# Reordered engine queues in an AdaLN transformer block: query tiles, probability copies, gate rows and a root

### Which function is being tuned?

```python
mod = (silu(c) @ wmod).reshape(2, 6, 1, 512)
sa, ca, ga, sb, cb, gb = (mod[:, i] for i in range(6))
ga = (2 * (ga >= 0) - 1) * maximum(abs(ga), 0.25)      # gb the same
h = layernorm(x) * (1 + ca) + sa
q, k, v = split(conv3(h) + conv_b, 3)                  # 512 -> 3 x 128, width-3 convolution
qh, kh, vh = q @ wq + bq, k @ wk + bk, v @ wv + bv     # 16 heads of 64, blocks of 128 tokens
o = softmax(causal(qh / 8 @ kh.T)) @ vh
x = x + ga * ((o @ wo + bo) @ proj_w + proj_b)
h = layernorm(x) * (1 + cb) + sb
x = x + gb * float16(h @ (ffn_w * scales).T)
```

### What was edited?

Seven places change. (1) ACT: the query copy 6 goes ahead of exponential group 1, which is cut in two; the value copy 3 and the query copy 7 stand between its halves. (2) DVE behind the convolution: the first `late_dot` goes ahead of key tile 2, the fourth ahead of the first maxima, the first gate ahead of the first inverse, and the dots around key tiles 6 and 7 shift by one. (3) DVE in the attention: copies of the transposed probabilities stand ahead of inverses, maximum 4 ahead of inverse 3, and the dots of the second norm and of the last gate come later. (4) PE: the first gate's rows are made behind the second score tile instead of ahead of it. (5) PE and ACT: the second gate's rows are made behind the second block's transposes and the last low part of block 0, into PSUM bank 1 instead of 7, and are copied behind the high parts of block 1. (6) POOL: the second root of the second norm stands ahead of the low part of block 0. (7) DVE: the last gate is worked out behind the second block's normalisation.

```diff
--- before.py
+++ after.py
@@ -224,7 +224,7 @@
 
             return bank[(2, 4, 2)[c] + d // 2][:, blk(d % 2)]
 
-        GA_BANK, GB_BANK = 6, 7
+        GA_BANK, GB_BANK = 6, 1
         HALVES = [slice(0, D // 2), slice(D // 2, D)]
         COLUMN_PARTS = [[slice(0, D)], HALVES]
 
@@ -440,8 +440,8 @@
             rsqrt(var2, rstd2, 1, slice(TB + 1, TB + 2))
             ffn_weights(2)
             ffn_weights(3)
+            rsqrt(var2, rstd2, 2, slice(TB + 2, TB + 3))
             h2_low(0)
-            rsqrt(var2, rstd2, 2, slice(TB + 2, TB + 3))
             h2_low(1)
 
         @block.scalar
@@ -499,15 +499,16 @@
                 act.wait_ge(v_ready, i + 1)
                 nc.scalar.copy(vh[:, i // 2, (i % 2) * D:(i % 2 + 1) * D], bank[V_BANK[i]][:, :]).then_inc(v_done, 1)
 
-            def exponentials(w):
+            def exponentials(w, heads=range(HB)):
                 act.wait_ge(max_done, w + 1)
                 if w >= 4:
 
                     act.wait_ge(pt_ready, w - 3)
-                for k in range(HB):
+                for k in heads:
                     ins = nc.scalar.activation(prob[:, w // 2 % 2, (w % 2) * HB + k, :], heads_of(s_bank(w))[:, k, :], ACT.Exp,
                                                bias=neg_max[:, w, k:k + 1], accum_out=row_sum[:, w, k:k + 1])
-                ins.then_inc(exp_done, 1)
+                if heads[-1] == HB - 1:
+                    ins.then_inc(exp_done, 1)
 
             def outputs(u, n):
                 heads, o_bank = o_parts(u)[n]
@@ -554,10 +555,11 @@
             values(0)
             values(1)
             values(2)
-            exponentials(1)
             queries(6)
+            exponentials(1, range(HB // 2))
             values(3)
             queries(7)
+            exponentials(1, range(HB // 2, HB))
             act.wait_ge(ga_ready, 1)
             nc.scalar.copy(ga_rows[:, :], bank[GA_BANK][:, :]).then_inc(ga_done, 1)
             exponentials(2)
@@ -577,10 +579,10 @@
             for e in range(2):
                 norm2_columns(0, e, h2_hi, h2_hid)
                 norm2_columns(0, e, h2, h2_done[0])
+            for e in range(2):
+                norm2_columns(1, e, h2_hi, h2_hid)
             act.wait_ge(gb_ready, 1)
             nc.scalar.copy(gb_rows[:, :], bank[GB_BANK][:, :]).then_inc(gb_done, 1)
-            for e in range(2):
-                norm2_columns(1, e, h2_hi, h2_hid)
             y16_out(0)
             y16_out(1)
             act.wait_ge(out1_ready[0], 1)
@@ -782,62 +784,62 @@
             for m in range(3):
                 conv_out(m)
             keys(0)
+            late_dot(GATE1, 0)
             keys(2)
-            late_dot(GATE1, 0)
-            keys(4)
             late_dot(GATE1, 1)
             late_dot(GATE1, 2)
+            keys(4)
+            late_dot(GATE1, 3)
             maxima(0)
             maxima(1)
             keys(5)
-            late_dot(GATE1, 3)
+            gate(GATE1, 0)
             inverses(0)
-            gate(GATE1, 0)
             late_dot(SHIFT2, 0)
-            keys(6)
-            inverses(1)
             late_dot(SHIFT2, 1)
             late_dot(SHIFT2, 2)
+            keys(6)
+            late_dot(SHIFT2, 3)
             keys(7)
-            late_dot(SHIFT2, 3)
             late_dot(SCALE2, 0)
+            inverses(1)
             late_dot(SCALE2, 1)
             maxima(2)
             maxima(3)
-            inverses(2)
             prob_columns(0)
             prob_columns(1)
+            inverses(2)
+            maxima(4)
             inverses(3)
-            maxima(4)
             maxima(5)
+            prob_columns(2)
+            inverses(4)
             late_dot(SCALE2, 2)
-            late_dot(SCALE2, 3)
-            dve.wait_ge(dot_done[SCALE2], DT)
-            nc.vector.tensor_scalar(scale2[:, :], modc[:, SCALE2, :], 1.0, None, ALU.add).then_inc(scale2_done, 1)
-            inverses(4)
-            prob_columns(2)
             prob_columns(3)
             inverses(5)
             maxima(6)
             maxima(7)
-            late_dot(GATE2, 0)
-            late_dot(GATE2, 1)
+            late_dot(SCALE2, 3)
+            dve.wait_ge(dot_done[SCALE2], DT)
+            nc.vector.tensor_scalar(scale2[:, :], modc[:, SCALE2, :], 1.0, None, ALU.add).then_inc(scale2_done, 1)
             prob_columns(4)
             inverses(6)
             prob_columns(5)
+            late_dot(GATE2, 0)
             inverses(7)
             last_normalise()
-            late_dot(GATE2, 2)
+            late_dot(GATE2, 1)
             prob_columns(6)
             scale_ffn()
             residual(0)
             norm2_variance(0)
-            late_dot(GATE2, 3)
+            late_dot(GATE2, 2)
             norm2(0)
             residual(1)
             norm2_variance(1)
+            late_dot(GATE2, 3)
+            norm2(1)
             gate(GATE2, 1)
-            norm2(1)
             h2_low(0)
             for e in range(2):
                 dve.wait_ge(t2v_ready, e + 1)
@@ -1087,14 +1089,14 @@
             for m in range(2):
                 qk_tile(7, m)
 
+            scores(1)
             pe.wait_ge(v_done, 4)
             pe.wait_ge(gate_done, 1)
             rows_of(gates[:, 0, :], bank[GA_BANK]).then_inc(ga_ready, 1)
-            scores(1)
             transpose_probs(0)
             transpose_probs(1)
+            scores(2)
             pe.wait_ge(ga_done, 1)
-            scores(2)
             outputs(0)
             transpose_probs(2)
 
@@ -1123,14 +1125,13 @@
             for e in range(2):
                 feed_forward(0, 0, h2_hi, e)
             feed_forward(0, 0, h2_lo, 0)
-            pe.wait_ge(gate_done, 2)
-            rows_of(gates[:, 1, :], bank[GB_BANK]).then_inc(gb_ready, 1)
 
             pe.wait_ge(y_done, 2)
             pe.wait_ge(x1_done, 3)
             norm_columns(1)
             feed_forward(0, 0, h2_lo, 1)
-            pe.wait_ge(gb_done, 1)
+            pe.wait_ge(gate_done, 2)
+            rows_of(gates[:, 1, :], bank[GB_BANK]).then_inc(gb_ready, 1)
             for e in range(2):
                 for n in range(2):
                     feed_forward(1, n, h2_hi, e)
```

### Where does the old version spend its time?

One profiled execution on the slowest core, in us unless ns is written; L12 is line 12 of the kernel. 1 busy time (PEld: TensorE's weight loads), 2 busy tenths in 40 slices (PEclk: granted clock), 3 DMA queues, 4 the chain that ended last, 5 costly groups with the idle time before them and its releaser, 6 DMA issues.

```text
span 74.1 us, 1355 instructions; the slowest of 8 cores (73.7 to 74.1 us)
## 1 busy us (share of the span) xinstructions
PE 60.7 (82%) x422; PEld 45.4 (61%) x422; DVE 54.3 (73%) x157; ACT 37.0 (50%) x127; POOL 33.6 (45%) x75
## 2 busy tenths in 40 slices
PE   3998998937929999999998794897999978399900
PEld 1333785927729998866464563776886866186700
DVE  1068740842977998579888986998979997967980
ACT  0654041050281047725998349595996412949410
POOL 5857929036089820000325605877756564323000
PEclk9999999999999999999999999999999999999999
DMA  0879999999999998999999661000000000000043
GB/s 0 254 149 292 281 329 307 339 322 309 371 321 325 316 327 307 362 323 342 338 350 287 192 183 49 0 0 0 0 0 9 0 0 0 0 0 0 0 161 122
DMA packets 4042, 13.47 MB, mean 182 GB/s; under 512 B 578, under 2 KB 1218, under 8 KB 3524
## 3 DMA queue, kind: packets, MB, share of 16 engines
q1 hardware_dynamic: 3744, 13.24, 56.2%
q10 hardware_dynamic: 292, 0.16, 0.7%
HBM read 12.87 MB, written 0.52 MB: 181 GB/s over the span
## 4 chain that ended last, share of the span: by engine, by line
PE 43%; DVE 19%; ACT 15%; POOL 9%; DMA 5%; issue 5%; ACTq 0%; POOLq 0%; DVEq 0%
PE bank L895 8%; PE bank L950 7%; ACT mod_area L508 6%; PE bank L1027 5%; DMA vec<-vecs 5%; PE bank L1014 4%; ACT h_hi L531 4%; PE bank L964 3%; DVE mod_area L612 3%; DVE late_w L612 3%; PE bank L983 3%; PE bank L996 3%; PE bank L1038 3%; POOL u_sum L358 3%; DVE neg_max L715 3%
## 5 line engine op out<-in xcount | busy, mean ns | idle before, releaser
L397 POOL TENSOR_TENSOR mod_area<-mod_area,row_inv 128x512 f32<-128x512 f32 x7 | 7.3, 1044 | 16.8 <-DVE row_inv L719 16.8
L508 ACT ACTIVATE mod_area<-bank,neg_max 128x128 f32<-128x128 f32 x32 | 11.3, 378 | 3.9 <-DVE neg_max L715 3.9
L895 PE MATMUL bank<-k_area,cw 128*128 128x128 f32 x72 | 9.7, 278 | 3.4 <-POOL k_area L353 3.4
L895 PEld LDWEIGHTS bank<-k_area,cw 128*128 128x128 f32 x72 | 8.7, 192 | 4.2 <-issue 4.2
L612 DVE SCALAR_TENSOR_TENSOR late_w<-late_w,bank 128x512 f32<-128x512 f32 x16 | 10.4, 677 | 0.0
L950 PE MATMUL bank<-c,w_qkv 128*128 128x256 f32 x32 | 7.7, 384 | 0.0
L508 ACT ACTIVATION_READ_ACCUMULATOR mod_area<-bank,neg_max 128x1 f32 x32 | 7.0, 218 | 0.0
L950 PEld LDWEIGHTS bank<-c,w_qkv 128*128 128x128 f32 x32 | 5.8, 189 | 1.8 <-issue 1.0
L865 PE MATMUL bank<-zeros 128*128 128x512 bf16 x14 | 5.9, 593 | 1.2 <-DVE zeros L625 1.2
L630 DVE TENSOR_TENSOR q_area<-u_sum,cw 128x384 f32<-128x384 f32 x3 | 1.7, 557 | 6.4 <-POOL u_sum L358 6.4
L466 ACT ACTIVATE k_area<-bank,scale 128x256 f32<-128x256 f32 x4 | 1.9, 473 | 7.8 <-DVE scale L623 7.8
(11 more groups left out here) (124 smaller groups left out, 132.8 us busy)
## 6 DMA issues: line engine op xcount, KB each, us to landing
late_w<-mod_late SPq DMA_DIRECT2D x4, 1024.0 KB, 21.6
mod_area<-mod SPq DMA_DIRECT2D x4, 512.0 KB, 11.0
cw<-conv_w SPq DMA_DIRECT2D x3, 576.0 KB, 11.2
w_qkv<-wqkv SPq DMA_DIRECT2D x3, 512.0 KB, 16.7
cw<-conv_w SPq DMA_DIRECT2D x3, 192.0 KB, 14.1
xr<-x SPq DMA_DIRECT2D x2, 256.0 KB, 3.5
wo_w<-wo SPq DMA_DIRECT2D x1, 512.0 KB, 21.6
w<-ffn_w SPq DMA_DIRECT2D x1, 512.0 KB, 24.1
```

The costliest lines, as they stand in the source:

```text
L397: nc.gpsimd.tensor_tensor(p, p, row_inv[:, w, :].unsqueeze(2).to_broadcast((P, HB, P)), ALU.mult).then_inc(norm_done, 1)
L508: ins = nc.scalar.activation(prob[:, w // 2 % 2, (w % 2) * HB + k, :], heads_of(s_bank(w))[:, k, :], ACT.Exp, bias=neg_max[:, w, k:k + 1], ...
L895: return nc.tensor.matmul(conv_part(m, i), weights, ht[:, d, i, :], start=d == 0 and i == DIRECT0, stop=d == DT - 1, skip_group_check=True)
```

### How fast was the old version?

| | before |
|---|---|
| device time, two runs | 76.25 and 80.6 us |
| the profiled execution: time, span | 76.25 us, 74.1 us |
| span of the 8 cores | 73.7 to 74.1 us |
| granted TensorE clock of the 8 cores | 0.986 to 1.0 |
| busy PE / DVE / ACT / POOL | 60.7 / 54.3 / 37.0 / 33.6 us |
| the chain of waits, share of the span: PE, DVE, ACT, POOL | 43%, 19%, 15%, 9% |

### Faster or slower?

Faster: a run takes 1.6% less time than it did.

With the change the kernel takes 75.28 us (median of 11 runs) against 76.56 us (median of 10); the ratio is 0.9835, 95% interval 0.9801 to 0.987: 1.65% faster, some 1.26 us. The ratio compares the means of the fast executions alone, 76.48 and 75.22 us, and leaves out the slow ones, 80.6 and 81.69 us before and 77.0 us after.

A forecast was written before the change was run, and what follows sets the result against it. No single engine bounds behind the convolution; the waits do. Of 0.5 us from attention plus 1 us from the root, about 0.6 us survives: 76.25 - 0.6 = 75.65 us, forecast as 75.7 us, 8 times in 10 between 74.7 and 76.8 us.

The forecast's parts named there:

- the second scores 0.75 us earlier: Behind the convolution: with queries inside exponential group 1 and one dot fewer, second score tile near 40.4 instead of 41.17 us.
- part of it given back by the gate rows behind them: On TensorE: gate rows, now between second scores and transposes, take back about 0.6 us.
- The feared wait for the gate copy: ACT's queue waits for late gate rows ahead of exponential group 2, likewise in the tail; each costs 0.6 us, giving 76.9 us.
- exponential group 4 no longer wait for its maximum: In the attention: with DVE's copies ahead of the inverses, ACT starts this group at 46.3 instead of 47.33 us.
- the attention stage should end about 0.5 us earlier: End of attention: only 0.5 us gained, as transposing group 3 still waits for its normalisation.
- 0.2 us was expected of its end: In the attention: the exponential that group 3's normalisation follows ends only some 0.2 us earlier.
- the second root move ahead in the tail: In the tail: POOL's root at 64.85 goes ahead of its subtraction; the normalised second block may come 1 us earlier.
- the gate copy then stand ahead of the cast: In the tail: the 0.59 us copy leaves the place ahead of the high parts, then precedes the cast DVE's closing products await.
- 0.1 us that survive of the tail: Forecast sum: of 0.5 us from attention plus 1 us from the root, about 0.6 us survives in all.

### Why was the prediction right in its direction and too small in one term?

Main cause of the outcome (1.65% faster, ratio 0.9835, interval 0.9801 to 0.987): the attention stage became shorter in two places that add up, and the tail passed that on. With all of the change but its tail part, the kernel took 75.2 us against 76.39 us before (ratio 0.9847, 0.9817 to 0.9877). Of this 1.17 us, the reordering behind the convolution alone gave 0.40 us (0.9947, 0.9928 to 0.9966) and the new order of DVE's copies, maxima, inverses and dots in the attention alone 0.60 us (0.9922, 0.989 to 0.9953).

- The prediction had the second scores 0.75 us earlier, with part of it given back by the gate rows behind them. Right: 0.72 us against the first scores (8.05 instead of 8.77 us), and with this part alone the second output products win 0.37 us and the kernel 0.40 us. The feared wait for the gate copy, which now stands directly ahead of exponential group 2, came in a smaller form: ACT copies at 42.62 us, about when the maximum is ready (two maxima take DVE 1.29 us from 42.03, an estimated 0.65 us each), so the exponentials start some 0.4 us later than they could, at 43.10 us, and still 0.51 us earlier than before (0.38 us against the first scores). On TensorE the gate rows take back 0.49 us, where about 0.6 us was expected: the transposes behind them (42.78 before, 42.42 us after) are 0.23 us earlier against the first scores.
- It had exponential group 4 no longer wait for its maximum and start at 46.3 instead of 47.33 us. Right on the wait: the 0.82 us are gone, with DVE's new list alone too. The start was put too late: it came at 45.86 us.
- That "the attention stage should end about 0.5 us earlier", as the transpose of group 3 still waits for its normalisation, is the step that failed: the mis-sized term, which measured 1.07 us at the second projection and 1.17 us in time. The transpose does wait, 0.75 us in the trace after, and the score tile behind it starts 0.61 us earlier (48.51 to 47.90), close to the 0.5. (The last exponential of group 3, which the normalisation follows, starts 0.50 us earlier, 46.02 to 45.52, where 0.2 us was expected of its end.) But the prediction took this for the only link and left out what comes behind it. The second output products also waited 0.42 us for DVE's copies, which stood behind an inverse and two dots (the first had waited 1.16 us for theirs), and exponential group 6 came late because group 4 had. Both went: the second output products start 1.10 us earlier (50.61 to 49.51), group 6 1.19 us earlier (51.53 to 50.34), and the second projection 1.07 us earlier against the first scores.
- It had the second root move ahead in the tail and the normalised second block come 1 us earlier. Right: it starts 2.17 us earlier (65.44 to 63.27), 1.0 us more than the stage ahead of it (61.12 to 59.92). Only 0.6 us of it reaches the high parts, as the two normalising instructions took 1.13 instead of 0.74 us beside POOL's subtraction, and as TensorE had products of block 0 ahead of its transposes, which start at 64.69 us.
- It had the gate copy then stand ahead of the cast that DVE's closing products wait for, and take most of the tail's gain. Right, and it took all: with the tail's changes alone the kernel took 76.2 us against 76.39 us (ratio 0.9981, 0.9957 to 1.0005), with the closing products where they were. With the copy taken away from the changed kernel (DVE reads the rows from PSUM) the ratio to before was 0.9751 (0.9703 to 0.98), and the closing products came 0.60 us earlier. By the Trainium skill, page "PSUM — Partial Sum Buffer", the queues of ScalarE, VectorE and GpSimdE are strict FIFO (section "Engine vs sequencer instructions"); the trace agrees, with high parts, copy and cast at 65.19, 66.68 and 67.16 us on ACT, although the sum that the cast reads was there by 66.20 us, where TensorE's last product of block 0 ends.

So the sum was 0.5 us from attention plus 0.1 us that survive of the tail, where 1.1 to 1.2 us and about 0.1 us or nothing were measured; 75.7 us was forecast and 75.28 us found, inside the range of 74.7 to 76.8 us. The gain of 1.26 us is about twice the 0.6 us of the forecast. That the time still came out only some 0.4 us below it is in part luck: the forecast counted from the one execution of 76.25 us, where the median before turned out to be 76.56 us.

Within DVE's list the room that the dots leave is not enough by itself. With the dots alone moved away from ahead of the copies, and copies, maxima and inverses as before, the kernel took 76.51 us against 76.18 us (ratio 1.0025, 0.9995 to 1.0056), though the second output products started 0.33 us earlier: the chain through maximum 4 and the exponentials was as long as the one through the copies and stayed, so exponential group 6 started as before, at 51.54 us against 51.53 us. Behind it the 0.17 us addition that moved with the dots stood ahead of two copies and cost 0.2 us more. Copies and maximum 4 ahead without the dots' move was not tried, so whether the order alone brings the 0.60 us stays open.

### What carries over to other kernels?

Where several in-order engines hand each other small tiles, a wait of 0.4 us in the trace is a gain only if no other chain of the same length runs beside it; follow the stage past the first wait that stays, and look which waits behind it would go too. Ahead of a wait on a queue, put what another engine needs next (copies, the next maximum), and after it what only fills. A copy moved off one critical place should not land in another: here 0.59 us of gate rows went from ahead of the high parts to ahead of the cast, and paid only when the copy itself was gone.

### What was not expected of the hardware?

DVE and POOL get in each other's way. The same DVE operation on 128x4 values took 0.90 us before, beside POOL's normalisation, and 0.17 us after, with POOL idle. Before, then after:

```profile
36.39 1.07 POOL L397 TENSOR_TENSOR mod_area<-mod_area,row_inv 128x512 f32<-128x512 f32 x1 [10.05 <-DVE row_inv L719]
...
36.59 0.90 DVE L688 TENSOR_SCALAR gate_tmp<-gate_tmp 128x4 f32<-128x4 f32 x1
```

```profile
35.45 0.17 DVE L690 TENSOR_SCALAR gate_tmp<-gate_tmp 128x4 f32<-128x4 f32 x1
```

The slow one ends at 37.49 us, right behind POOL at 37.46. DVE's last multiplication for the second gate, of two 128x4 operands, took 0.60 us before, beside POOL's subtraction, and 0.16 us after, with POOL idle. The Trainium skill, page "SBUF — State Buffer", section "Who interferes with whom", has it that a DVE `tensor_scalar` in a 2-port mode and a GpSimd instruction exclude one another, and whichever comes second waits out the whole of the first; the lines above agree, and so do the 1.13 us of the normalising pair in the tail against 0.74 us. DVE's maxima and copies out of PSUM kept their 0.66 to 0.69 us throughout, beside POOL too.

The recorded length of an exponential grows in a long row without waits, from 0.37 us (43.10) to 0.49 us (48.74) in the trace after (group mean 403 against 378 ns), while the starts within a group stay 0.34 to 0.36 us apart: the longer record is no slower work. Why it grows, no run here shows.
